# Decoder kernel, delta-rule stage: the "no spike" flag made by VectorE instead of ScalarE, and a write-out of ScalarE put ahead of the beta sigmoid

## The chip, the cores and the metric

The kernel runs on one core of a Trainium2 chip as a single launch. The metric is the device time of that launch in microseconds; a comparison is made between medians of several runs on the same chip. The profile is one execution recorded by the hardware profiler; its own device time stands in the table below beside its span (first to last instruction).

The engines: TensorE (PE for its matmuls, PEld for its weight loads), VectorE (DVE), ScalarE (ACT), GpSimd (POOL) and SyncE (SP), which issues the DMAs. Each engine works through its own list of instructions strictly in program order, and they meet only at semaphores.

## The reference, cut to what matters

Two decoder layers on x of 64 sequences x 64 tokens x 128 channels, all float32: self-attention, cross-attention and a mixture of experts, then a gated delta rule with spiking gates, a gated attention and a second mixture of experts. The change lies in the delta rule:

```python
def step(carry, ins):                       # one token; 8 heads of 64
    s, mem = carry
    qt, kt, vt, dt, at, bt = ins
    mem = DECAY * mem + dt
    spike = (mem > THR)                     # forward value
    mem = mem - spike * THR
    alpha = sigmoid(at + asp * spike)
    beta = sigmoid(bt[..., None] + sum(spike * bsp, -1))
    active = (sum(abs(spike), -1) > 0)      # does the head have any spike?
    alpha = where(active > 0, alpha, 1)
    beta = beta * active
    s = s * alpha[..., None]
    pred = einsum('bhk,bhkv->bhv', kt, s)
    s = s + (beta * kt)[..., None] * (vt - pred)[:, :, None, :]
    out = einsum('bhk,bhkv->bhv', qt, s)
```

## The kernel before, in words

The stages run one after the other with a barrier between them: `attentions`, `sparse_moe0`, `delta_front`, `delta`, `gated`, `sparse_moe1`. The change is in `delta` alone. There the 64 sequences go in NG = 8 groups of 8 sequences (T = 512 columns). The heads are held in pairs, hp = 0 to 3. In place of the scan over tokens, each group of 64 tokens is solved as a triangular system, by doubling over levels.

One loop `for it in range(-2, NG + 1)` is written out by hand on each engine. Block `it` holds three kinds of work, interleaved in a fixed order:

- **core** (it = 0 to 7): the triangular solve of group it. PE makes `products` of six levels into four PSUM banks (`PAIR`), DVE copies them under a mask into `AP` (`masked`, line 2726) and scales keys and queries by the decays (`scale`, lines 2749 and 2751); POOL scales `kr` and the decays. Then come `first_inverse` (DVE, lines 2757 and 2760: an add and a transpose for each hp), the Newton-like steps `ax` and `xw` on PE with their PSUM written out by ACT (`w_out`, line 2477; `x_out`, lines 2483 and 2485), and at the end `values`, `y`, `o`.
- **front** (it = -1 to 6): keys, queries, gates of group it + 1. In it, `f_cb` on PE (lines 2165 and 2167) counts the spikes of each head into rows 64 to 95 of a PSUM bank and writes the logit of beta into rows 96 to 127.
- **tail** (it = 1 to 8): the norm, output projection (`t_wo`, line 2189, on PE; `t_gated`, line 2789, on DVE) and feed-forward of group it - 1.

All front and tail work of PE goes through two PSUM banks `J` in the fixed order `FILLS`; a fill waits until the fill two places before it has been read. The order around the change is: k of hp 2, k of hp 3, `cb`, `wo`, q of hp 0, q of hp 1. So q of hp 0 waits for the readers of `cb` (semaphore `cb_rd`), and q of hp 1 for the reader of `wo`.

The products of a level use the PAIR banks again, and wait for the masked copy of two places before:

```python
def pair_free(g, stage_, hp):
    n = 28 * g + 4 * stage_ + hp
    if stage_ > 0 or hp >= 2:
        pe.wait_ge(s["masked"], n - 1)
```

So products of stage 2, hp 0 wait for the masked copy of stage 1, hp 2; products of stage 2, hp 2 wait for the masked copy of stage 2, hp 0. (Stage = level + 1; `products(it, 1, ...)` is stage 2.)

The flag for "no spike in this head": ACT's `f_cb` makes relu(1 - count) in `au[64:96]` (line 2513), which is 1 or 0; a row of weights of 1e30 turns it into +1e30 in the logit of alpha, and DVE's `f_beta` (line 2845) sets beta to 0 where the flag is not 0. ACT's `f_cb` has two instructions, first the copy of the logit of beta (line 2509), then the relu.

At the end of a block ACT loads the table of Sigmoid (line 2605), does `f_beta` (the sigmoid of beta, line 2537), `w_out(it, 5)`, `f_alpha` (four sigmoids, line 2531), `x_out(it, 5)`. PE does `ax(it, 5)` (lines 2260 and 2269), `f_kr(it + 1, 0)` (line 2151), which waits for DVE's `f_beta`, then `xw(it, 5)` (line 2291). In `ax`, hp 2 waits until `w_out` has read hp 0.

DVE also runs a serial recurrence over the 64 tokens (`membrane`, lines 2772 to 2776) in pieces between its other work.

Of the kernel before, what the change touches and what calls it, by code (L numbers as in the profile page):

```python
# [10 lines left out]
ALU = mybir.AluOpType  # L11
ACT = mybir.ActivationFunctionType
# [14 lines left out]
HDP = HD // 2  # L27
# [32 lines left out]
def build(nc, x, ctxT, ctx_tok, small, const, cmask, cmaskT, lmask, sel, norm_sel, w_self, w_cross, w_moe0, w_delta, w_moe1, b2, out,):  # L60
    with ExitStack() as top:
        stage, runs = [""], [0]

        def sb(name, shape, dt=F32, ctx=top):
            return ctx.enter_context(nc.sbuf_tensor(f"{stage[0]}{name}", shape, dt))
# [1929 lines left out]
        def delta():  # L1995
# [29 lines left out]
            def nth_of(kind, g, j=0):  # L2025
                return PER_GROUP[kind] * g + j + 1

            def body(ctx, s, block):
# [23 lines left out]
                log_eps = sb("log_64_eps", [128, 1], ctx=ctx)  # L2052
                ones = sb("one", [128, 1], ctx=ctx)
                zzT = sb("z_out_t", [128, T], ctx=ctx)
# [380 lines left out]
                def _(act):  # L2435
# [69 lines left out]
                    def f_cb(g):  # L2505
                        act.wait_ge(s["cb_ps"], g + 1)
                        if g >= 1:
                            act.wait_ge(s["kr_ps"], nth_of("kr", g - 1, 3))
                        act.activation(hrows[BETA, :], J[at_fill["cb", g, 0] % 2][96:128, :], ACT.Copy).then_inc(s["logit"], 1)
                        if g >= 1:  # L2510
                            act.wait_ge(s["al_ps"], nth_of("al", g - 1, 3))
                            act.wait_ge(s["beta"], g)
                        act.activation(au[64:96, :], J[at_fill["cb", g, 0] % 2][64:96, :], ACT.Relu, bias=ones[64:96, :], scale=-1.0)\
                            .then_inc(s["cb_rd"], 1)

# [48 lines left out]
                    for it in range(-2, NG + 1):  # L2564
# [40 lines left out]
                        act.preload_act_table(ACT.Sigmoid)  # L2605
                        if front:
                            f_beta(it + 1)
                        if core:
                            w_out(it, 5)
                        if front:  # L2610
                            f_alpha(it + 1)
                        if core:
# [93 lines left out]
                def _(dve):  # L2706
# [129 lines left out]
                    def f_bk(g):  # L2836
                        for j in range(HDP):
                            dve.wait_ge(s["bk_ps"], nth_of("bk", g, j))
                            x_ = kq[:, g % 2, 0, j, :]
                            dve.tensor_tensor(x_, x_, J[at_fill["bk", g, j] % 2][:, :], ALU.mult).then_inc(s["bk_rd"], 1)  # L2840

                    def f_beta(g):
                        dve.wait_ge(s["sigmoid"], g + 1)
                        dve.wait_ge(s["cb_rd"], g + 1)
                        dve.scalar_tensor_tensor(hrows[BETA, :], au[64:96, :], 0.0, hrows[BETA, :], ALU.is_equal, ALU.mult)\  # L2845
                            .then_inc(s["beta"], 1)
# [10 lines left out]
                    for r in (32, 64, 96):  # L2857
                        dve.tensor_copy(nsel[r:r + 16, 0:HDP, :], nsel[0:16, 0:HDP, :])
                    dve.tensor_scalar(wD[64:72, 4, :], nsel[0:8, 0:HDP, :].rearrange("p j d -> p (j d)"), 1e30, None, ALU.mult)
                    dve.memset(ones[:, :], 1.0)  # L2860
                    dve.wait_ge(s["const_set"], 1)
# [19 lines left out]
                    for it in range(-1, NG + 1):  # L2881
# [8 lines left out]
                        if core:  # L2890
                            for hp in range(HDP):
                                masked(it, 1, hp)
                                scale(it, 0, hp)
                            for hp in range(HDP):
                                first_inverse(it, hp)
                        if tail:
                            t_gated(it - 1)
                        if core:
                            for hp in range(HDP):
                                masked(it, 2, hp)  # L2900
                                scale(it, 1, hp)
# [531 lines left out]
```

## Time and profile before

| | |
|---|---|
| runs | 2812.78, 2821.57, 2823.59 us; median 2821.57 |
| profiled execution, its own time | 2812.78 us |
| its span | 2811.0 us |
| stage `delta`, blocks 0 to 7 | from about 1150 to 2300 us of the span |
| a block with core, front and tail | 143 to 147 us |
| PE, DVE, ACT, POOL busy over the span | 83%, 58%, 35%, 26% |

Line numbers are those of the kernel before. In a row of the timeline stand the start, the duration, the engine, the line, the operation with output and inputs, and how many instructions are merged; in brackets the idle time of that engine just before and who ended it. Where merged instructions overlap in the pipeline, the next row may start before the duration is over; steps are then read from start to start.

### The profile page before, as it was taken

Reading aid. Unit: us, or ns where it says so; the run is one execution under the profiler, and the core shown is the slowest. Engines: PE = TensorE matmul, PEld = TensorE weight load, DVE = VectorE, ACT = ScalarE, POOL = GpSimd, SP = SyncE. Lnnn points to the kernel's source line nnn. Section 1 sums busy time; section 2 is a strip of 40 time slices with the busy share of each in tenths; the row PEclk is TensorE's granted clock in tenths of the full one; section 3 lists DMA queues with packets and bytes.
Section 4 is the critical chain, followed back from the end, with each engine's and each line's share of the span. In section 5 each row is a group of like instructions: output and inputs, shape, how many; then the busy total and the mean of one; then the engine's idle time right before and its main releaser. Section 6 shows DMA issues by size and latency. Waiting matters only on the chain. (4 is left out here: it accounts for less than half of the span.)

```text
span 2811.0 us, 74075 instructions
## 1 busy us (share of the span) xinstructions
PE 2325.9 (83%) x31128; PEld 1626.2 (58%) x31167; DVE 1626.6 (58%) x4399; ACT 973.7 (35%) x1918; POOL 730.4 (26%) x852
## 2 busy tenths in 40 slices
PE   7899989999768775889999999999998968947664
PEld 4666666666665531466656565656566737636553
DVE  4454655554463365687777777777755432576334
ACT  3343444343312252344344443343433432311222
POOL 0110101010005472314141414142322200203663
PEclk9897999897759977799999999999998975556776
DMA  4000000000021222000000000000000010010114
GB/s 155 9 1 9 9 9 5 1 1 1 1 72 39 64 87 101 2 3 24 3 25 3 25 3 25 3 25 3 6 3 3 6 58 36 2 30 24 44 43 114
DMA packets 42506, 75.80 MB, mean 27 GB/s; under 512 B 5988, under 2 KB 27244, under 8 KB 39620
## 3 DMA queue, kind: packets, MB, share of 16 engines
q1 hardware_dynamic: 35140, 56.63, 5.9%
q0 software_dynamic: 7040, 14.43, 1.8%
q8 instruction: 252, 4.13, 0.6%
q14 instruction: 74, 0.61, 0.1%
HBM read 46.73 MB, written 24.31 MB: 25 GB/s over the span
## 5 line engine op out<-in xcount | busy, mean ns | idle before, releaser
L2637 POOL TENSOR_TENSOR delta_scaled_beta_k<-delta_scaled_beta_k,delta_decays 128x256 f32<-128x256 f32 x160 | 124.1, 775 | 356.5 <-issue 168.1
L2726 DVE COPY_PREDICATED delta_neg_a_and_p_t<-delta_level_int,bank 128x256 f32<-128x256 uint8 x384 | 179.3, 538 | 59.9 <-PE bank L2245 58.9
L2269 PEld LDWEIGHTS bank<-delta_inverse,delta_neg_a_and_p_t 64*64 64x64 f32 x5120 | 176.4, 145 | 46.7 <-issue 46.7
L2269 PE MATMUL bank<-delta_inverse,delta_neg_a_and_p_t 64*64 64x64 f32 x5120 | 199.1, 232 | 0.0
L683 POOL TENSOR_TENSOR attn_probs<-attn_probs,attn_row_sum 128x512 f32<-128x512 f32 x64 | 65.3, 1042 | 394.6 <-DVE attn_row_sum L766 394.6
L2477 ACT ACTIVATE delta_two_less_ax<-bank 128x512 f32<-128x512 f32 x160 | 94.1, 597 | 205.6 <-PE bank L2269 205.4
L303 PE MATMUL bank<-attn_z_self_t,weights_sb 128*128 128x256 f32 x512 | 150.9, 446 | 15.0 <-DVE attn_cross_values L741 11.4
L2245 PE MATMUL bank<-weights_sb,delta_scaled_beta_k 64*64 64x64 f32 x6144 | 125.8, 224 | 36.9 <-DVE delta_neg_a_and_p_t L2726 31.6
L2245 PEld LDWEIGHTS bank<-weights_sb,delta_scaled_beta_k 64*64 64x64 f32 x6144 | 107.4, 136 | 71.5 <-DVE delta_neg_a_and_p_t L2726 41.9
L312 PE MATMUL bank<-attn_w_value_out,attn_z_self_t 128*64 128x512 f32 x512 | 146.1, 698 | 2.1 <-DVE attn_z_value_out L706 1.4
L2291 PE MATMUL bank<-delta_two_less_ax,delta_inverse_t 64*64 64x64 f32 x4096 | 134.3, 219 | 4.4 <-issue 4.4
L750 DVE TENSOR_REDUCE attn_row_max<-bank 128x8 f32<-128x512 f32 x128 | 82.5, 686 | 91.4 <-PE bank L392 62.0
L303 PEld LDWEIGHTS bank<-attn_z_self_t,weights_sb 128*128 128x128 f32 x512 | 106.0, 219 | 45.1 <-issue 21.5
L2291 PEld LDWEIGHTS bank<-delta_two_less_ax,delta_inverse_t 64*64 64x64 f32 x4096 | 127.9, 136 | 5.6 <-issue 5.5
L2151 PE MATMUL bank<-delta_head_rows,norm_sel 16*128 16x512 f32 x192 | 120.2, 727 | 10.1 <-DVE delta_head_rows L2845 3.6
L2483 ACT ACTIVATE delta_inverse<-bank 128x512 f32<-128x512 f32 x128 | 76.4, 597 | 136.2 <-PE bank L2291 136.2
L574 ACT ACTIVATE attn_z_value_out<-bank 128x512 f32<-128x512 f32 x96 | 57.0, 594 | 169.3 <-PE bank L312 169.3
L2655 POOL TENSOR_TENSOR delta_kq_squared<-weights_sb 128x512 f32<-128x512 f32 x64 | 70.8, 1136 | 123.0 <-PE bank L2146 114.8
L2751 DVE TENSOR_TENSOR weights_sb<-weights_sb,delta_decays 128x512 f32<-128x512 f32 x128 | 98.1, 766 | 0.0
L1392 POOL DMA_INDIRECT moe_z_sorted<-z_rows,moe_take_row x71 | 68.7, 968 | 112.6 <-DVE moe_take_row L1684 91.3
L1543 ACT ACTIVATE moe_hidden<-moe_pre_gelu 128x256 f32<-128x256 f32 x71 | 29.6, 416 | 195.3 <-DVE moe_pre_gelu L1705 115.2
L392 PEld LDWEIGHTS bank<-attn_cross_keys,attn_cross_queries 32*128 32x128 f32 x1024 | 77.9, 235 | 31.3 <-issue 31.2
(536 smaller groups left out, 5226.3 us busy)
## 6 DMA issues: line engine op xcount, KB each, us to landing
delta_drives<-front_drive SPq DMA_DIRECT2D x7, 1024.0 KB, 3.9
weights_sb<-in_w_moe_dram SPq DMA_DIRECT2D x1, 4352.0 KB, 15.4
z_rows<-moe_z_all SPq DMA_DIRECT2D x16, 256.0 KB, 2.3
delta_odd_spikes<-delta_drives SPq DMA_DIRECT2D x4, 1024.0 KB, 5.0
weights_sb<-moe_outs SPq DMA_DIRECT2D x8, 512.0 KB, 7.3
weights_sb<-delta_drives SPq DMA_DIRECT2D x3, 1024.0 KB, 4.9
weights_sb<-in_w_delta_dram SPq DMA_DIRECT2D x1, 2816.0 KB, 9.8
weights_sb<-in_ctx_tok_dram SPq DMA_DIRECT2D x8, 264.0 KB, 5.9
```

The lines of the kernel that those rows point to most:

```text
L303: last = pe.matmul(out_[:, i * 256:(i + 1) * 256], wA[:, 0 if kind == "q" else 1, m * 128:(m + 1) * 128], zA[:, g % 2, :], start=True, sto ...
L312: last = pe.matmul(out_[64 * hh:64 * hh + 64, :], zA[:, g % 2, 64 * b:64 * b + 64], vo[:, hh, 512 * half:512 * half + 512], start=True, st ...
L392: last = pe.matmul(bank[i][:, at:at + S], q4[r, b, 2 * jp:2 * jp + 2, :].rearrange("p j t -> p (j t)"), kB[r, b * S:(b + 1) * S], start=jp ...
L750: dve.tensor_reduce(mx[:, o % 2, h, :], ps[h], AX, ALU.max).then_inc(s["max"], 1)
L2151: return pe.matmul(out_[:, :], nsel[r, j, :], hrows[r, :], start=start, stop=True)
L2245: last = pe.matmul(two[eo][rows(sg), b4 * 64:b4 * 64 + 64], kr[r, hp, t], second(kq[r, g % 2, :, hp, t], c), start=b < 2, stop=True, skip_ ...
L2269: last = pe.matmul(out_[rows(sg), u], AP[rows(sg), hp, eo, b4, 0, :], X[rows(sg), hp, u], start=False, stop=True, skip_group_check=True)
L2291: last = pe.matmul(out_[rows(sg), u], lhsT, rhs, start=b == 0, stop=True, skip_group_check=True)
L2477: act.activation(W[:, hp, :], bank[4 + hp % 2][:, :], ACT.Copy).then_inc(s["w"], 1)
L2637: pool.tensor_tensor(r_[:, :, 0, :], r_[:, :, 0, :], a_[:, :, 1, 0:1].to_broadcast([128, T // (2 * c), c]), ALU.mult)
L2726: last = dve.copy_predicated(second(AP[:, hp, eo, :, :, :].rearrange("p b i n -> p (b i) n"), c), m_, PAIR[hp % 2][eo][:, :].rearrange("p ...
L2751: dve.tensor_tensor(v, v, f.unsqueeze(1).to_broadcast([128, 2, m, c]), ALU.mult).then_inc(s["scaled_kq"], 1)
```

## The change

1. The flag is made by DVE. ACT's relu is gone, and with it the tile `ones`. A new `f_cb` on DVE waits for ACT's copy of the logit, then reads the same PSUM bank and writes 1e30 where the count is 0, else 0. The row of weights that stood at 1e30 is now 1.
2. DVE's `f_cb` is placed in the middle of stage 1 of the core: after the masked copies and scales of hp 0 and 1, ahead of those of hp 2 and 3.
3. `t_gated` on DVE goes ahead of the four `first_inverse`, where it had been behind them.
4. On ACT, `w_out(it, 5)` goes ahead of the sigmoid of beta.

```diff
@@ ACT f_cb @@
                         act.activation(hrows[BETA, :], J[at_fill["cb", g, 0] % 2][96:128, :], ACT.Copy).then_inc(s["logit"], 1)
-                        if g >= 1:
-                            act.wait_ge(s["al_ps"], nth_of("al", g - 1, 3))
-                            act.wait_ge(s["beta"], g)
-                        act.activation(au[64:96, :], J[at_fill["cb", g, 0] % 2][64:96, :], ACT.Relu, bias=ones[64:96, :], scale=-1.0)\
-                            .then_inc(s["cb_rd"], 1)
@@ ACT, end of a block @@
                         act.preload_act_table(ACT.Sigmoid)
+                        if core:
+                            w_out(it, 5)
                         if front:
                             f_beta(it + 1)
-                        if core:
-                            w_out(it, 5)
-                        if front:
                             f_alpha(it + 1)
@@ DVE @@
+                    def f_cb(g):
+                        dve.wait_ge(s["logit"], g + 1)
+                        if g >= 1:
+                            dve.wait_ge(s["al_ps"], nth_of("al", g - 1, 3))
+                        dve.tensor_scalar(au[64:96, :], J[at_fill["cb", g, 0] % 2][64:96, :], 0.0, 1e30, ALU.is_equal, ALU.mult)\
+                            .then_inc(s["cb_rd"], 1)
+
                     def f_beta(g):
                         dve.wait_ge(s["sigmoid"], g + 1)
-                        dve.wait_ge(s["cb_rd"], g + 1)
@@ DVE, before the loop @@
-                    dve.tensor_scalar(wD[64:72, 4, :], nsel[0:8, 0:HDP, :].rearrange("p j d -> p (j d)"), 1e30, None, ALU.mult)
-                    dve.memset(ones[:, :], 1.0)
+                    dve.tensor_copy(wD[64:72, 4, :], nsel[0:8, 0:HDP, :].rearrange("p j d -> p (j d)"))
@@ DVE, in a block @@
                         if core:
-                            for hp in range(HDP):
+                            for hp in (0, 1):
                                 masked(it, 1, hp)
                                 scale(it, 0, hp)
+                        if front:
+                            f_cb(it + 1)
+                        if core:
+                            for hp in (2, 3):
+                                masked(it, 1, hp)
+                                scale(it, 0, hp)
+                        if tail:
+                            t_gated(it - 1)
+                        if core:
                             for hp in range(HDP):
                                 first_inverse(it, hp)
-                        if tail:
-                            t_gated(it - 1)
-                        if core:
                             for hp in range(HDP):
                                 masked(it, 2, hp)
                                 scale(it, 1, hp)
```

## Rows read from the trace of the kernel before

**Rows 1.** The page, busy time, share of the span and instructions of each engine.
```profile
PE 2325.9 (83%) x31128; PEld 1626.2 (58%) x31167; DVE 1626.6 (58%) x4399; ACT 973.7 (35%) x1918; POOL 730.4 (26%) x852
```

**Rows 2.** Windows, one block: PE, PEld, DVE, ACT, POOL busy; clock; DMA share; GB/s.
```profile
1440.00:1583.00 143.00, 131.98 (x2653) 87.99 (x2651) 108.31 (x269) 57.97 (x99) 45.66 (x55) 0.96 0.04 14
```

**Rows 3.** Timeline of PE in block 2, around the spike counts and stage 2.
```profile
1441.23 1.04 PE L2167 MATMUL bank<-group_conv_out,delta_count_and_beta_w 128*32 128x512 f32 x2
...
1445.97 1.16 PE L2245 MATMUL bank<-weights_sb,delta_scaled_beta_k 64*64 64x64 f32 x64
...
1448.98 0.70 PE L2245 MATMUL bank<-weights_sb,delta_scaled_beta_k 64*64 64x64 f32 x32
1449.88 0.70 PE L2245 MATMUL bank<-weights_sb,delta_scaled_beta_k 64*64 64x64 f32 x32 [0.21 <-DVE delta_neg_a_and_p_t L2726]
```

**Rows 4.** Timeline of DVE in block 2, stage 1 to stage 3.
```profile
1432.04 1.28 DVE L2726 COPY_PREDICATED delta_neg_a_and_p_t<-delta_level_int,bank 128x256 f32<-128x256 uint8 x2
...
1435.87 1.31 DVE L2726 COPY_PREDICATED delta_neg_a_and_p_t<-delta_level_int,bank 128x256 f32<-128x256 uint8 x2
...
1440.08 0.68 DVE L2757 TENSOR_TENSOR delta_inverse_t<-delta_neg_a_and_p_t,delta_two_eye 128x512 f32<-128x512 f32 x1
...
1446.22 0.65 DVE L2789 SCALAR_TENSOR_TENSOR weights_sb<-delta_gate,bank 128x512 f32<-128x512 f32 x1
1446.79 0.72 DVE L2726 COPY_PREDICATED delta_neg_a_and_p_t<-delta_level_int,bank 128x256 f32<-128x256 uint8 x1
...
1460.36 0.76 DVE L2726 COPY_PREDICATED delta_neg_a_and_p_t<-delta_level_int,bank 128x256 f32<-128x256 uint8 x2 [1.59 <-PE bank L2245]
```

**Rows 5.** Timeline of ACT in block 2: the logit's copy and the relu.
```profile
1442.31 0.59 ACT L2509 ACTIVATE delta_head_rows<-bank 32x512 f32<-32x512 f32 x1 [3.96 <-PE bank L2167]
1442.92 0.68 ACT L2513 ACTIVATE a_alpha_hidden_and_empty<-bank,delta_one 32x512 f32<-32x512 f32 x1
```

**Rows 6.** Two lines from 1150 us on: durations min/median/max, first and last start.
```profile
L2509 ACT ACTIVATE delta_head_rows<-bank x7: 590/590/591, 1166.2 to 2023.3; 32x512 f32<-32x512 f32 x7
...
L2845 DVE SCALAR_TENSOR_TENSOR delta_head_rows<-a_alpha_hidden_and_empty,delta_head_rows x7: 681/683/683, 1250.7 to 2111.4; 32x512 f32<-32x512 f32 x7
```

**Rows 7.** Timeline of POOL in block 2: the squares of the keys.
```profile
1442.52 4.93 POOL L2655 TENSOR_TENSOR delta_kq_squared<-weights_sb 128x512 f32<-128x512 f32 x4
```

**Rows 8.** Timeline of DVE and PE in block 7, which has no front.
```profile
2163.05 0.68 DVE L2757 TENSOR_TENSOR delta_inverse_t<-delta_neg_a_and_p_t,delta_two_eye 128x512 f32<-128x512 f32 x1
...
2168.36 0.65 DVE L2789 SCALAR_TENSOR_TENSOR weights_sb<-delta_gate,bank 128x512 f32<-128x512 f32 x1
2168.93 0.71 DVE L2726 COPY_PREDICATED delta_neg_a_and_p_t<-delta_level_int,bank 128x256 f32<-128x256 uint8 x1
...
2170.26 1.13 PE L2245 MATMUL bank<-weights_sb,delta_scaled_beta_k 64*64 64x64 f32 x32 [5.05 <-DVE delta_neg_a_and_p_t L2726]
2172.00 1.13 PE L2245 MATMUL bank<-weights_sb,delta_scaled_beta_k 64*64 64x64 f32 x32 [0.61 <-DVE delta_neg_a_and_p_t L2726]
```

**Rows 9.** Windows in block 7 around that wait, columns as in rows 2.
```profile
2169.00:2170.00 1.00, 0.00 (x0) 0.00 (x0) 1.00 (x3) 0.00 (x0) 0.00 (x0) 0.50 0.00 0
2170.00:2175.00 5.00, 4.13 (x91) 3.39 (x93) 5.00 (x10) 0.00 (x0) 2.79 (x5) 0.50 0.02 5
```

**Rows 10.** Timeline of ACT, DVE and PE at the end of block 2.
```profile
1532.68 0.72 ACT L2537 ACTIVATE delta_head_rows<-delta_head_rows,delta_beta_bias 32x512 f32<-32x512 f32 x1
...
1536.99 0.60 ACT L2477 ACTIVATE delta_two_less_ax<-bank 128x512 f32<-128x512 f32 x1 [0.80 <-PE bank L2269]
...
1533.43 0.68 DVE L2845 SCALAR_TENSOR_TENSOR delta_head_rows<-a_alpha_hidden_and_empty,delta_head_rows 32x512 f32<-32x512 f32 x1 [3.06 <-ACT delta_head_rows L2537]
...
1534.07 0.39 PE L2260 MATMUL bank<-delta_two_eye_bf,ident_bf 128*128 128x512 bf16 x1 [0.62 <-ACT delta_two_less_ax L2477]
...
1536.87 1.12 PE L2151 MATMUL bank<-delta_head_rows,norm_sel 16*128 16x512 f32 x2
...
1540.71 0.51 PE L2291 MATMUL bank<-delta_inverse_t,delta_two_less_ax 64*64 64x64 f32 x10 [0.71 <-ACT delta_inverse_t L2485]
```

More of the change, by code:

```diff
@@ L2052, in body @@
                 log_eps = sb("log_64_eps", [128, 1], ctx=ctx)
-                ones = sb("one", [128, 1], ctx=ctx)
                 zzT = sb("z_out_t", [128, T], ctx=ctx)
@@ L2605, in _ @@
                         act.preload_act_table(ACT.Sigmoid)
-                        if front:
-                            f_beta(it + 1)
                         if core:
@@ L2610, in _ @@
                         if front:
+                            f_beta(it + 1)
                             f_alpha(it + 1)
@@ L2890, in _ @@
                         if core:
-                            for hp in range(HDP):
+                            for hp in (0, 1):
                                 masked(it, 1, hp)
                                 scale(it, 0, hp)
-                            for hp in range(HDP):
-                                first_inverse(it, hp)
+                        if front:
[4 more added lines that the diff above has]
+                                scale(it, 0, hp)
                         if tail:
@@ L2898, in _ @@
                         if core:
+                            for hp in range(HDP):
+                                first_inverse(it, hp)
                             for hp in range(HDP):
```

## The prediction

> **What bounds the kernel now.** I read the page's busy times first, then the windows of one block of the delta stage, then the timelines of PE, DVE and ACT side by side at the two places that the change touches. The page shows PE at 83% of the span and nothing else near it [rows 1]. In a block with core, front and tail PE is busy 132 of 143 us, DVE 108, ACT 58 [rows 2]. So PE sets the pace, but it is not alone: the short waits between its groups of products are waits for DVE. At stage 2 PE does the products of hp 0 and 1 at 1445.97 and those of hp 2 at 1448.98 without a wait, and at 1449.88 it waits 0.21 us for the masked copy of hp 1 [rows 3]. That copy belongs to a run in which DVE has no idle time at all from 1432.04 to past 1449: stage 1, four `first_inverse`, `t_gated`, stage 2 [rows 4]. DVE and PE are both just in time there, and what puts DVE back by more than about one microsecond puts PE back. The reader is to see two things in those rows: the masked copy of stage 2, hp 0 starts at 1446.79, and DVE's first idle time after it is 1.59 us before stage 3, a wait for PE. That idle time belongs to a PE that is itself on time, so it gives nothing to a PE that is late.
>
> **Part 1: the wait inside DVE's stage 1.** The new `f_cb` of DVE waits for ACT's copy of the logit. That copy can't be earlier than PE's spike counts: it starts at 1442.31, after 3.96 us in which ACT waits for line 2167, and ends at 1442.90 [rows 5]. PE comes to those counts in the same order as before, and they end at 1442.27 [rows 3]. DVE comes to the place of `f_cb` when it has done hp 0 and 1 of stage 1, at 1435.87 [rows 4]. So DVE stands still for 7.0 us. Queued behind it are the masked copies and scales of hp 2 and 3, `t_gated`, `first_inverse`, and then the masked copies of stage 2, for which PE waits. Step by step for block 2:
> - start of `f_cb` 1442.93, since DVE's `f_beta` starts 0.03 us after the sigmoid that it waits for ends (1532.68 + 0.72, then 1533.43 [rows 10]).
> - its duration is not in the trace. The nearest row is DVE's own `f_beta`, 32 x 512 float32, 0.68 us [rows 6]; the bounds are 0.4 and 0.8. End 1443.6.
> - hp 2 and 3 of stage 1: 3.8 us, as hp 0 and 1 took (1432.04 to 1435.87, with POOL idle at their start, as it will be here; hp 2 and 3 took 4.2 [rows 4]). End 1447.4.
> - `t_gated`: 0.57 from start to start [rows 4]. It reads `wo`, done by 1445.97 when PE goes on [rows 3]. End 1448.0. PE wants its bank for q of hp 1 at about that time too, so moving it ahead of `first_inverse` keeps that where it was and wins nothing.
> - four `first_inverse`: 1440.08 to 1446.22 = 6.14 us, partly beside POOL's squares [rows 4, 7]; in block 7, where no squares are beside them, 5.31 (2163.05 to 2168.36 [rows 8]). The squares wait for POOL's scaling of hp 3, which moves back as well, and so lie beside `first_inverse` again: I take 6.1, with 5.3 as the lower bound. End 1454.1, against 1446.79 before: 7.3 us late.
> - PE starts the products of stage 2, hp 3, 3.07 us after the masked copy of hp 0 starts (2168.93 to 2172.00 in block 7, where PE waits for the same copies [rows 8]): 1457.2 against 1449.88 [rows 3], again 7.3 us late.
>
> From there PE and DVE are late together, so the 7.3 us stay in the block. Seven blocks have both core and front, as the seven copies of line 2509 show [rows 6]: 7 x 7.3 = 51.1 us. PE's own wait is about 6 us long in each.
>
> **Part 2: the clock after that wait.** Block 7 shows such a wait: PE is idle 5.05 us before line 2245 and then takes 1.13 us for 32 matmuls that took 0.70 elsewhere [rows 3, 8]; the granted clock is 0.50 from 2169 to 2175 at least, that is 1.2 in place of 2.4 GHz, some 5 us of it after PE has resumed [rows 9]. Here PE resumes at about 1455.5 with hp 2 and is fed by DVE up to 1457.2; what is left of the 5 us, 3.3 us, is work on the path (products of hp 3, q, alpha) that takes twice as long. Half of 3.3 is 1.6 us per block, 7 x 1.6 = 11.2 us. Bounds: 0, if the clock stays up, and 3.0, if the whole stretch counts.
> The Trainium skill, page TensorE: Matmul & The Clock Gate, section Terms, prices it in another way: the penalty is the whole throttled time times the share of the clock that is missing. By that rule 6 us at half clock cost 3.0 us per block, and the whole sum would end 9.8 us higher. In the rows one of the 6 us is idle time and part of the rest is hidden behind DVE, which is why I keep 1.6; no row separates the two yet.
>
> **Part 3: `w_out` ahead of the sigmoid of beta.** Before, the sigmoid (0.72 us) stands in front of `w_out(5, 0)`, and PE waits 0.62 us for that at 1534.07; later PE waits 0.71 us at 1540.71 because the first `x_out` comes behind `f_alpha` [rows 10]. After, the first wait is gone, and the last `w_out`, which follows `ax`, starts at 1536.99 - 0.62 = 1536.37 and ends at 1536.97. Only then comes the sigmoid (to 1537.7), then DVE's `f_beta`, and PE's `f_kr(0)`, which is in front of all of `xw(5)` in PE's order. PE can start it about 0.15 us after `f_beta` ends: 1537.7 + 0.7 + 0.15 = 1538.5 against 1536.87, 1.6 us late. `f_alpha` is then over before `x_out` is due, so the 0.71 us wait is given back: net +0.9 us per block, 7 x 0.9 = 6.3 us. Bounds: 0.9 if the clock holds, 2.4 with 1.5 us of half clock after a PE wait of 2.3 us. What else waits: DVE sits in `f_beta` some 4.3 us longer, and the rest of `membrane` behind it is later by as much; it had long idle times behind it (DVE's 108 busy of 143 us [rows 2]), so I cost that at nothing; with that cover gone it would be up to 1 us per block.
>
> **Edits at nothing.** ACT saves the relu, 0.68 us in each block [rows 5]. It lies after the logit's copy, and ACT then waits for q, which PE does at about 1447, after `wo`. The bank of `cb` is read by DVE at 1443.6, just as the relu had read it at 1443.6, so `cb_rd` is not earlier. The dropped memset and the copy in place of a multiply are one instruction each ahead of the loop. Block 7, block 8 and the other stages are untouched.
>
> **Sum.** 51.1 + 11.2 + 6.3 = 68.6 us on the profiled execution's 2812.8: 2881. That execution is the fastest of three runs and 8.8 us under their median, so the median after should lie between 2881 and 2890; I say 2885, 2.2% slower.
>
> **The rivals.**
> - A, hidden: DVE's wait is harmless because DVE has room, and only the gain of part 3 is left. DVE's busy share of 58% [rows 1] speaks for it. It would give at most (0.62 + 0.71) x 7 = 9.3 us of gain, 2803 on the profiled time, faster by 0.3% or no change that can be told. Its condition is that the counts are ready when DVE comes to them; they are 6.4 us late, and DVE's next real idle time is behind the copies for which PE waits. To win over 0.5% (14 us) more than these two waits would have to go. Chance of no change 0.04, of a gain 0.02.
> - B, partly taken up: DVE's idle 1.59 us before stage 3 [rows 4] and the clock take nothing: 7 x (7.3 - 1.59) + 6.3 = 46 us, 2859. It needs a PE that catches up behind the wait, and PE is busy 92% of the block. Chance 0.17.
> - C, dearer: each wait costs its whole half-clock stretch. Then it is 7 x (7.3 + 3.0 + 2.4) = 89 us, 2902. Rows 9 speak for it in that the clock does fall, rows 8 against it. Chance 0.15.
> - Forecast: 0.62.
>
> **Range.** From 2855 (case B, `first_inverse` at 5.3) to 2910 (case C on the median of the runs). What a measurement of this kernel can tell from no change is about 0.5%, 14 us. Slower by more than that 0.94, within it 0.04, faster 0.02.
>
> **What would show it.** In the profile after: DVE waits some 7 us for ACT's line 2509 in each of seven blocks, 49 us in all; PE waits some 6 us for DVE before the products of stage 2, hp 2, with the granted clock at 0.50 behind it; the wait of 0.62 us in `ax(5)` is gone and one of about 2.3 us for DVE's `f_beta` stands before `f_kr(0)`; a block takes some 153 us in place of 143. I am wrong if DVE's `f_cb` starts with a short wait (the counts come earlier than I think), or if the block grows by less than 7 us although DVE waits 7 us: then the lateness is made good somewhere between stage 2 and the end of the block.

## The result and the profile after

The changed kernel took 2897.48 us (median of 2903.73, 2898.83, 2896.13 and 2892.11). The kernel before took 2817.18 us on the same chip (median of four). The ratio is 1.028, with a 95% interval of 1.024 to 1.033: 79 us slower, where 68.6 us had been summed up. The profiled executions are further apart, 2903.73 against 2812.78. The stages outside the delta stage take 1578 to 1605 us in the profiled executions of this study, so below I compare the delta stage and single blocks. One more run of the changed kernel took 7392 us; the comparison left it out.

The page after, busy times, answers to [rows 1]: PE's busy time has grown by 36 us with the same number of matmuls, DVE's by 8, ACT's has fallen by 4.
```profile
PE 2361.8 (81%) x31128; PEld 1655.3 (57%) x31167; DVE 1634.3 (56%) x4406; ACT 969.8 (33%) x1910; POOL 732.5 (25%) x852
```
Windows over the delta stage (from its bias matmul to the first of the gated stage), first of the kernel before, then of the changed one. The columns are those of [rows 2].
```profile
1096.90:2307.20 1210.30, 1091.78 (x21224) 718.15 (x21225) 807.61 (x1914) 473.99 (x800) 358.42 (x444) 0.93 0.03 10
```
```profile
1101.70:2398.70 1297.00, 1122.73 (x21224) 739.86 (x21225) 813.63 (x1922) 470.06 (x792) 358.80 (x444) 0.90 0.03 10
```
The stage holds 86.7 of the 91 us between the two profiled executions. PE is busy 31.0 us longer with the same 21,224 matmuls, at a mean clock of 0.90 in place of 0.93, and it is idle 55.8 us longer. So some two thirds of the loss are waits and one third is work at a lower clock.

The two lines of [rows 6] have this answer in the changed kernel's source view: the new `f_cb`, and what DVE waited for ahead of it (total us, number).
```profile
L2839 DVE TENSOR_SCALAR a_alpha_hidden_and_empty<-bank x8: 689/689/689, 1115.4 to 2099.5; 32x512 f32<-32x512 f32 x8
its engine sat idle before it (us, times) until:
  ACT delta_head_rows L2508: 68.3, 8
```
Eight waits; the first lies ahead of the loop's first block with core. The seven in blocks 0 to 6 are 7.82, 8.61, 7.00, 8.64, 10.00, 7.27 and 8.41 us, together 57.8. The longest four (8.41 us and more) are in the four blocks whose granted clock is 0.50 to 0.60 from 9 to 6 us ahead of the logit's copy, so that the counts come later.

DVE's timeline in block 2 after, stage 1 to stage 2, answers to [rows 4]:
```profile
1470.29 0.69 DVE L2839 TENSOR_SCALAR a_alpha_hidden_and_empty<-bank 32x512 f32<-32x512 f32 x1 [7.00 <-ACT delta_head_rows L2508]
...
1474.87 0.67 DVE L2782 SCALAR_TENSOR_TENSOR weights_sb<-delta_gate,bank 128x512 f32<-128x512 f32 x1
1475.47 1.02 DVE L2750 TENSOR_TENSOR delta_inverse_t<-delta_neg_a_and_p_t,delta_two_eye 128x512 f32<-128x512 f32 x1
...
1482.07 0.69 DVE L2719 COPY_PREDICATED delta_neg_a_and_p_t<-delta_level_int,bank 128x256 f32<-128x256 uint8 x1
```
PE's timeline there, from the spike counts on, answers to [rows 3]:
```profile
1468.58 1.04 PE L2166 MATMUL bank<-group_conv_out,delta_count_and_beta_w 128*32 128x512 f32 x2
...
1483.38 1.13 PE L2244 MATMUL bank<-weights_sb,delta_scaled_beta_k 64*64 64x64 f32 x32 [6.64 <-DVE delta_neg_a_and_p_t L2719]
1485.13 1.13 PE L2244 MATMUL bank<-weights_sb,delta_scaled_beta_k 64*64 64x64 f32 x32 [0.62 <-DVE delta_neg_a_and_p_t L2719]
...
1491.27 0.38 PE L2259 MATMUL bank<-delta_two_eye_bf,ident_bf 128*128 128x512 bf16 x1
```
Take the counts as the common clock: they are at 1441.23 before and at 1468.58 after, 27.35 apart. DVE stands 7.00 us in `f_cb`. The masked copy of stage 2, hp 0 then comes at 1482.07 - 27.35 = 1454.7 against 1446.79, 7.9 us late. PE waits 6.64 us for the copies of hp 2, and its 32 matmuls take 1.13 us where they had taken 0.70.

Windows around that wait answer to [rows 9]:
```profile
1474.00:1479.00 5.00, 2.63 (x40) 1.17 (x36) 4.93 (x7) 1.19 (x2) 4.31 (x5) 0.99 0.00 0
1479.00:1482.00 3.00, 0.00 (x0) 0.00 (x0) 2.93 (x5) 0.00 (x0) 3.00 (x3) 0.50 0.00 0
1482.00:1487.00 5.00, 3.00 (x65) 2.38 (x66) 5.00 (x10) 0.00 (x0) 2.64 (x5) 0.50 0.01 3
1487.00:1490.00 3.00, 3.00 (x6) 1.14 (x4) 3.00 (x5) 0.94 (x2) 1.65 (x4) 0.64 0.01 3
```
PE has no matmul from 1479 to 1482 while DVE is busy and the granted clock is 0.50; the clock comes back in the last window. POOL's squares lie beside `first_inverse` again (POOL busy 3 of 3 us).

The end of block 2 after, ACT, DVE and PE, answers to [rows 10]:
```profile
1570.40 0.60 ACT L2476 ACTIVATE delta_two_less_ax<-bank 128x512 f32<-128x512 f32 x1
...
1574.02 0.60 ACT L2476 ACTIVATE delta_two_less_ax<-bank 128x512 f32<-128x512 f32 x1 [0.80 <-PE bank L2268]
1574.64 0.72 ACT L2531 ACTIVATE delta_head_rows<-delta_head_rows,delta_beta_bias 32x512 f32<-32x512 f32 x1
...
1575.39 0.68 DVE L2844 SCALAR_TENSOR_TENSOR delta_head_rows<-a_alpha_hidden_and_empty,delta_head_rows 32x512 f32<-32x512 f32 x1 [7.30 <-ACT delta_head_rows L2531]
...
1576.22 1.09 PE L2150 MATMUL bank<-delta_head_rows,norm_sel 16*128 16x512 f32 x2 [2.25 <-DVE delta_head_rows L2844]
1577.24 3.27 PE L2290 MATMUL bank<-delta_inverse_t,delta_two_less_ax 64*64 64x64 f32 x65
```
Both short waits for ACT are gone, and one of 2.25 us for DVE's `f_beta` stands in their place. The clock falls behind it, and two hp of `xw` take 3.27 us where the same ones had taken 2.08 in the kernel before:
```profile
1537.92 2.08 PE L2291 MATMUL bank<-delta_inverse_t,delta_two_less_ax 64*64 64x64 f32 x64
```

Block 2 from its spike counts to the next ones, first of the kernel before, then of the changed one, answers to [rows 2]:
```profile
1441.23:1584.54 143.31, 132.29 (x2653) 88.12 (x2652) 108.62 (x269) 57.97 (x99) 45.66 (x56) 0.96 0.04 14
```
```profile
1468.58:1626.16 157.58, 138.16 (x2654) 91.27 (x2653) 109.12 (x269) 57.50 (x98) 46.23 (x55) 0.91 0.04 12
```
It is 14.3 us longer. Over blocks 0 to 5 the growth is 8.7 to 14.5 us, 12.0 on average (154.9 in place of 142.8).

Where in the block is that lost? Measured from the counts, PE's first `ax` matmul behind stage 2 comes 9.3 to 10.8 us later than before in each of blocks 0 to 6 (mean 10.1). Between PE's first `ax` of level 5 and `f_kr(0)` another 1.6 us are lost in each (6.3 us before, 7.9 after). From `f_kr(0)` to PE's next work behind `xw(5)` 0.9 us come back where the clock stays up (blocks 1 and 3) and 0.6 us more are lost where it falls (the other five). So the price of parts 1 and 2 is 10.1 us per block and that of part 3, locally, between 0.7 and 2.2. The rest of the spread from block to block comes from half-clock stretches at other places, which both kernels have in some blocks and not in others.

### The profile page after: what moved, and what is told of

It is laid out like the page before. It is cut to its first block and busy times, and to the rows that moved or that the text cites. A ratio compares the mean times of both kernels' runs of the same rounds, so it can differ in the third digit from the quotient of the medians.

```text
span 2901.9 us, 74066 instructions
## 1 busy us (share of the span) xinstructions
PE 2361.8 (81%) x31128; PEld 1655.3 (57%) x31167; DVE 1634.3 (56%) x4406; ACT 969.8 (33%) x1910; POOL 732.5 (25%) x852
## 5 line engine op out<-in xcount | busy, mean ns | idle before, releaser
L2244 PE MATMUL bank<-weights_sb,delta_scaled_beta_k 64*64 64x64 f32 x6144 | 136.1, 234 | 85.6 <-DVE delta_neg_a_and_p_t L2719 79.2
L2244 PEld LDWEIGHTS bank<-weights_sb,delta_scaled_beta_k 64*64 64x64 f32 x6144 | 116.0, 145 | 122.6 <-DVE delta_neg_a_and_p_t L2719 98.1
L2465 ACT ACTIVATE weights_sb<-bank 128x512 f32<-128x512 f32 x64 | 38.1, 597 | 178.2 <-PE bank L2131 178.2
```

What stands on the lines that cost most here:

```text
L2244: last = pe.matmul(two[eo][rows(sg), b4 * 64:b4 * 64 + 64], kr[r, hp, t], second(kq[r, g % 2, :, hp, t], c), start=b < 2, stop=True, skip_ ...
```

## The experiments

Two theories were to be told apart first. Theory 1 (the prediction): DVE's wait in the middle of stage 1 costs most of the time, `w_out` ahead of the sigmoid a little, and the flag's work on DVE nothing. Theory 2: moving ACT's order at the end of the block is as dear as DVE's wait, or the loss is DVE's added work. Ratios are to the kernel before on the same chip, with 95% intervals.

### One part of the change each

**The changed kernel with ACT's old order at the end of the block.**
```
@@ ACT, end of block
                        act.preload_act_table(ACT.Sigmoid)
+                        if front:
+                            f_beta(it + 1)
                         if core:
                             w_out(it, 5)
                         if front:
-                            f_beta(it + 1)
                             f_alpha(it + 1)
```


> The changed kernel with the order on ACT at the end of a block put back (sigmoid of beta ahead of w_out of level 5); the flag stays on DVE in the middle of stage 1. Wait theory: DVE still waits 7 to 10 us for the logit in each of seven blocks and PE's stage 2 is 9 to 11 us late (wait and clock), so +66 to +75 us against the kernel before; only the 0.7 to 2.2 us per block of the moved sigmoid (5 to 15 us) are given back. Rival theory, the end of the block is the main cost: less than +40 us.

Measured 1.0246 (1.0218 to 1.0274), +69.1 us. DVE waits 53.2 us ahead of `f_cb` in the seven blocks. The main cost is the wait in stage 1, as theory 1 has it.

**The kernel before with ACT's new order alone** (the diff above the other way round, on the kernel before).

> The kernel before with only w_out of level 5 put ahead of the sigmoid of beta. Wait theory: PE's waits of 0.62 and 0.71 us go, one of 2.3 us before f_kr(0) comes; net +0.9 us per block where the clock stays at its upper level and +2.2 where it falls, +6 to +15 us in all (0.2 to 0.5%). Rival theory, the end of the block is the main cost: +40 us or more. If the move was a gain: -4 to -9 us.

Measured 1.0058 (1.0035 to 1.0081), +16.3 us. That is just above the expected range, and well above the 6.3 us that the prediction took. In the trace the delta stage is 18.4 us longer, and that of the kernel above 73.1: together 91.5, against 86.7 with both. The two costs add up, within the few us by which single executions differ; neither hides in the other. The source view shows what the move did: how long DVE sat in `f_beta`, and how long PE sat behind it (total, number).
```profile
L2844 DVE SCALAR_TENSOR_TENSOR delta_head_rows<-a_alpha_hidden_and_empty,delta_head_rows x7: 681/682/1094, 1250.6 to 2129.3; 32x512 f32<-32x512 f32 x7
its engine sat idle before it (us, times) until:
  ACT delta_head_rows L2537: 49.4, 7
who waited for it (us, times):
  PE bank L2151: 16.2, 7
```
16.2 / 7 = 2.3 us of PE's wait per block. It replaces 0.62 + 0.71 us, which leaves 1.0 per block. For the other 1.3 the trace shows the clock: in six of the seven blocks it falls behind this wait. In block 2 it does, and PE's next work behind `xw(5)` starts 6.44 us after `f_kr(0)`; in block 3, where it holds, 4.90 us after. In the kernel before it is 5.85, with the wait of 0.71 us in it.

**The changed kernel with the flag put where nothing waits.** `f_cb` and `t_gated` come behind `first_inverse`; ACT's new order is kept.
```
@@ DVE, stage 1
-                            for hp in (0, 1):
+                            for hp in range(HDP):
                                 masked(it, 1, hp)
                                 scale(it, 0, hp)
+                            for hp in range(HDP):
+                                first_inverse(it, hp)
                         if front:
                             f_cb(it + 1)
...
```


> The changed kernel with DVE's f_cb and t_gated behind the four first_inverse; flag on DVE and moved sigmoid both kept. Wait theory: DVE comes to f_cb at about the time the logit is there (0 to 0.5 us of wait), pays 0.7 us for it, and the time is that of the kernel before plus the moved sigmoid plus up to 0.7 us x 7: +6 to +20 us. Rival theory, the flag on DVE itself or its PSUM read is what costs: still +60 us or more.

Measured 1.0085 (1.0055 to 1.0114), +23.9 us, a little above the range. DVE has no wait ahead of `f_cb` any more, and what is left agrees with what ACT's order costs alone within the two intervals (15 to 32 and 10 to 23 us).

**Only the flag's engine changed**: as the last kernel, with ACT's old order too.

> Flag on DVE behind first_inverse, and the order on ACT as before: only the engine of the flag is changed. Wait theory: 0.7 us of DVE work per block in a place where DVE is just in time for PE, 0 to +8 us. Rival theory, the relu taken from ACT is worth something: -3 us or more below the kernel before.

Measured 1.0002 (0.9985 to 1.0019), +0.6 us. DVE's extra instruction, the relu taken off ACT and the other small edits together cost and bring nothing that can be measured (within 5 us either way). Its row in block 2 carries no wait:
```profile
1436.34 0.69 DVE L2840 TENSOR_SCALAR a_alpha_hidden_and_empty<-bank 32x512 f32<-32x512 f32 x1
```

### The same wait in other sizes

**The flag two hp later**: behind stage 1's four hp, ahead of `first_inverse`; ACT's order is the old one.
```
@@ DVE, stage 1 (from the changed kernel)
-                            for hp in (0, 1):
+                            for hp in range(HDP):
                                 masked(it, 1, hp)
                                 scale(it, 0, hp)
                         if front:
                             f_cb(it + 1)
                         if core:
-                            for hp in (2, 3):
-                                masked(it, 1, hp)
-                                scale(it, 0, hp)
+                            for hp in range(HDP):
+                                first_inverse(it, hp)
                         if tail:
                             t_gated(it - 1)
...
```


> A smaller dose of the same wait: flag on DVE behind all four masked copies and scales of stage 1 but ahead of first_inverse, t_gated behind it, order on ACT as before. Wait theory: DVE comes there at 1440.1 in block 2 and the logit is there at 1442.9, so DVE waits 2.8 us (not 7.0), stage 2 is 3.5 to 4 us late, the clock costs 0 to 1.5 us: +25 to +39 us. Rival theory, any flag on DVE ahead of first_inverse costs the same because it breaks the run of DVE: +65 us.

Measured 1.0092 (1.0058 to 1.0126), +25.9 us. DVE's waits are 3 to 4 us now:
```profile
1297.09 0.69 DVE L2840 TENSOR_SCALAR a_alpha_hidden_and_empty<-bank 32x512 f32<-32x512 f32 x1 [2.76 <-ACT delta_head_rows L2508]
...
1448.33 0.69 DVE L2840 TENSOR_SCALAR a_alpha_hidden_and_empty<-bank 32x512 f32<-32x512 f32 x1 [4.18 <-ACT delta_head_rows L2508]
```

**The kernel before with only `t_gated` ahead of `first_inverse`.** Nothing of the flag or of ACT's order is changed. If a wait on DVE at this place is what costs, a wait for another producer must cost the same.
```
@@ DVE (on the kernel before)
                                 masked(it, 1, hp)
                                 scale(it, 0, hp)
-                            for hp in range(HDP):
-                                first_inverse(it, hp)
                         if tail:
                             t_gated(it - 1)
                         if core:
+                            for hp in range(HDP):
+                                first_inverse(it, hp)
```


> The kernel before with only t_gated put ahead of the four first_inverse. Wait theory: DVE comes there at 1440.1 in block 2 and PE's output projection is done at 1446.0, so DVE waits 5.9 us in blocks 1 to 6 (about 1 us in block 7), stage 2 is as much late, and with 1 to 2 us for the clock it is +40 to +50 us. In the changed kernel this wait is hidden behind the one for the logit. Rival theory, DVE's room takes it up: within 10 us of the kernel before.

Measured 1.0175 (1.0123 to 1.0227), +49.2 us. DVE waits for PE's `wo` in blocks 1 to 7: 5.92, 7.32, 7.51, 7.53, 8.34, 7.53 and 1.37 us, 45.5 in all; the kernel before waits 2.9 us there. DVE and then PE in block 2:
```profile
1452.56 0.69 DVE L2789 SCALAR_TENSOR_TENSOR weights_sb<-delta_gate,bank 128x512 f32<-128x512 f32 x1 [7.32 <-PE bank L2189]
...
1459.78 0.75 PE L2245 MATMUL bank<-weights_sb,delta_scaled_beta_k 64*64 64x64 f32 x32 [4.25 <-DVE delta_neg_a_and_p_t L2726]
```
In the changed kernel `t_gated` stands at the same place and waits for nothing (1474.87 above), since DVE is already 7 us late when it comes to it. So the two moves don't add up: the second uses the lateness that the first made.

| kernel | DVE's wait at the moved instruction, all blocks | time over before |
|---|---|---|
| flag behind `first_inverse`, old ACT order | 0 | +0.6 |
| flag behind hp 3, old ACT order | 25.6 | +25.9 |
| `t_gated` moved alone | 45.5 | +49.2 |
| flag behind hp 1, old ACT order | 53.2 | +69.1 |

Each microsecond in which DVE stands there comes out as 1.0 to 1.3 us of time, whatever DVE waits for.

### The clock's part

The question left was what the half clock behind the waits costs. The means was to fill PE's wait with matmuls into a bank whose content nothing reads, so that PE is not idle there.

**Six fillers ahead of stage 2, hp 2, in the changed kernel.**
```
@@ PE, stage 2
+                        if core and front:
+                            if it >= 1:
+                                pe.wait_ge(s["u"], 4 * it)
+                            for _ in range(6):
+                                pe.matmul(bank[4][:, :], IDENT, h[:, it % 3, :], start=True, stop=True, ...)
                         if core:
                             products(it, 1, 2, 3)
```


> The changed kernel, with six extra matmuls of 128 x 512 (about 5.8 us at the upper clock, results not used) on PE in each block where it waits for DVE ahead of the products of stage 2, hp 2. They take the place of idle time, so only the clock changes: it should stay at its upper level there. Own estimate of the clock's part, 1.6 us per block: 10 to 15 us less than the changed kernel, +65 to +70 us against the kernel before. By the whole throttled time, 3.0 us per block: 20 us less or more. If the clock has no part in it: no change or a little slower than the changed kernel.

Measured 1.0286 (1.0256 to 1.0316), +80.4 us: missed, no gain. It tells little about the clock, since PE was still idle 1.46 and 1.04 us there and the clock was 0.66 from 1480 to 1485:
```profile
1479.12 0.71 PE L2244 MATMUL bank<-weights_sb,delta_scaled_beta_k 64*64 64x64 f32 x32 [1.46 <-DVE delta_neg_a_and_p_t L2724]
...
1480.87 1.14 PE L2244 MATMUL bank<-weights_sb,delta_scaled_beta_k 64*64 64x64 f32 x32 [1.04 <-DVE delta_neg_a_and_p_t L2724]
```

**Seven fillers ahead of hp 2 and one ahead of hp 3.**
```
@@ PE, stage 2 (as above, with)
+                            for _ in range(7):
...
-                            products(it, 1, 2, 3)
+                            products(it, 1, 2)
+                        if core and front:
+                            pe.matmul(bank[4][:, :], IDENT, h[:, it % 3, :], start=True, stop=True, ...)
+                        if core:
+                            products(it, 1, 3)
```


> The changed kernel with seven extra matmuls ahead of the products of stage 2, hp 2, and one more ahead of those of hp 3, so that PE has under 0.6 us of idle time there (with six it still had 1.46 and 1.04 us, and the clock fell). If the clock stays up here, PE comes to ax(1) about 1.5 us earlier per block, and the time is 10 us under the changed kernel. If it falls all the same, idle time isn't what brings it down, and the time is that of the changed kernel or up to 5 us above.

Measured 1.0278 (1.0238 to 1.0318), +77.9 us: the expected 10 us are not seen, but the intervals of this ratio and of the changed kernel's are 11 to 13 us to either side, so the medians neither show nor exclude them. Locally it did what was wanted. First the windows of block 2 over the wait and the stretch behind it, then PE's rows:
```profile
1457.00:1462.00 5.00, 4.71 (x11) 1.73 (x10) 4.90 (x8) 0.00 (x0) 4.25 (x3) 1.00 0.00 0
1462.00:1470.00 8.00, 7.66 (x108) 3.90 (x108) 7.96 (x16) 1.33 (x3) 5.03 (x8) 1.00 0.00 1
```
```profile
1447.54 1.05 PE L2166 MATMUL bank<-group_conv_out,delta_count_and_beta_w 128*32 128x512 f32 x2
...
1468.35 0.38 PE L2259 MATMUL bank<-delta_two_eye_bf,ident_bf 128*128 128x512 bf16 x1
```
The clock stays at 1.00, and the first `ax` matmul comes 20.8 us behind the counts, against 22.7 in the changed kernel. Over blocks 1 to 6 the delay against the kernel before is 7.9 us where it had been 9.3 to 10.8. So the half clock costs 1.4 to 2.9 us per block there, some 2.1, and DVE's lateness the other 7.9. That saves 12.7 us in the six blocks; the delta stage as a whole is only 7.4 us shorter (1289.6 against 1297.0), so part of it is lost again elsewhere in the block.

**Two fillers in PE's wait ahead of `f_kr(0)`**, on the kernel before with ACT's new order.
```
@@ PE, end of block
+                        if core and front:
+                            pe.wait_ge(s["masked"], 28 * (it + 1))
+                            for _ in range(2):
+                                pe.matmul(bank[0][:, :], IDENT, h[:, it % 3, :], start=True, stop=True, ...)
```


> The kernel before with only w_out of level 5 ahead of the sigmoid, and two extra matmuls of 128 x 512 (about 1.9 us at the upper clock, results not used) in PE's wait ahead of f_kr(0). If the fall of the clock after that wait is what makes the move cost 2.3 us per block where its waits alone give 0.9, the time goes down to +5 to +9 us over the kernel before (from +16), and less half-clock time stands at the end of the blocks. If the waits alone cost it, it stays at +16.

Measured 1.0066 (1.0043 to 1.0089), +18.5 us: missed, the same as without fillers. PE's wait for `f_beta` is nearly gone (from the source view of that instruction; it was 16.2):
```profile
who waited for it (us, times):
  PE bank L2151: 2.8, 7
```
Behind it the clock stays up and 0.9 us come back as they should, but in blocks 0 to 3 the stretch a little later takes 1.5 us longer than in the kernel before. The clock falls there, some 12 to 20 us behind `f_kr(0)`, where it had held in the kernel before: the loss has moved. Why it falls there instead is not settled; I have no experiment that holds it up over a whole block.

### The other way round: what ACT's order can bring

If waits at this place cost what they measure, then the waits of 0.62 and 0.71 us, and one of 2.69 us for ACT's `w_out` of the stage before, should be worth taking away, without the 2.25 us that the change paid for it.

**`w_out` and `x_out` in pieces, between the activations of the next block**, on the kernel before. `w_out` of level 3 goes ahead of the load of ACT's silu table.
```
@@ ACT
+                            w_out(it, 5, 0)
                         if front:
                             f_beta(it + 1)
                         if core:
-                            w_out(it, 5)
+                            w_out(it, 5, 1, 2, 3)
                         if front:
-                            f_alpha(it + 1)
+                            f_alpha(it + 1, 0, 1)
                         if core:
-                            x_out(it, 5)
+                            x_out(it, 5, 0, 1)
+                        if front:
+                            f_alpha(it + 1, 2, 3)
+                        if core:
+                            x_out(it, 5, 2, 3)
...
-                            f_nrm(it + 1)
-                        act.preload_act_table(ACT.Silu)
+                            f_nrm(it + 1, core)
...
-                            w_out(it, 3)
+                            w_out(it, 3, *((2, 3) if front else ()))
+                        act.preload_act_table(ACT.Silu)
```
The first two hp of `w_out` of level 3 are issued inside `f_nrm`, between its last activations.

> A version that goes the other way, from the kernel before: flag on ACT; at the end of a block only w_out of hp 0 is ahead of the sigmoid of beta, and two of the four sigmoids of alpha go behind the first two x_out; and in the norm of the keys w_out of level 3, hp 0 and 1, are set between the logarithms and exponentials, the table of Silu is loaded behind w_out. Wait theory: PE's waits of 0.62, 0.71 and 2.69 us per block go, with 0 to 1.5 us of clock: 7 x (4.0 to 5.5) = -28 to -38 us. Rival theory, PE's waits for ACT are taken up elsewhere: within 10 us of the kernel before.

Measured 0.9928 (0.9904 to 0.9953), 20.2 us faster (13 to 27): less than expected. The row of the kernel before and the rows of this one, PE and DVE at the end of that stage in block 2:
```profile
1493.30 0.61 PE L2260 MATMUL bank<-delta_two_eye_bf,ident_bf 128*128 128x512 bf16 x1 [2.69 <-ACT delta_two_less_ax L2477]
```
```profile
1486.39 0.23 DVE L2786 SCALAR_TENSOR_TENSOR delta_membrane<-weights_sb 128x32 f32<-128x32 f32 x1
1486.65 0.69 DVE L2828 TENSOR_TENSOR delta_kq_squared<-delta_silu_or_square,bank 128x512 f32<-128x512 f32 x1
1487.25 0.75 DVE L2736 COPY_PREDICATED delta_neg_a_and_p_t<-delta_level_int,bank 128x256 f32<-128x256 uint8 x2
...
1488.06 1.13 PE L2245 MATMUL bank<-weights_sb,delta_scaled_beta_k 64*64 64x64 f32 x32 [3.45 <-DVE delta_neg_a_and_p_t L2736]
```
The waits for ACT's `w_out` (22.6 us in the kernel before) are gone, but PE now comes to stage 5 sooner than DVE, which is still in a piece of `membrane`. PE's waits for the masked copies of the levels went from 31.6 to 47.7 us over the delta stage. In the profiled executions that stage is only 8.3 us shorter (1202.0 against 1210.3); where the rest of the 20 us comes from is not shown.

**The same with `membrane` cut anew**, so that less of it lies ahead of stage 5. The numbers are tokens; the last piece comes behind DVE's `f_kr(1)`.
```
@@ DVE, the pieces of membrane at their places in the block
-                            membrane(it + 2, 0, 26)
+                            membrane(it + 2, 0, 20)
...
-                            membrane(it + 2, 26, 40)
+                            membrane(it + 2, 20, 34)
...
-                            membrane(it + 2, 40, 50)
+                            membrane(it + 2, 34, 44)
...
-                            membrane(it + 2, 50, 57)
+                            membrane(it + 2, 44, 51)
...
-                            membrane(it + 2, 57, S)
+                            membrane(it + 2, 51, 58)
...
+                            membrane(it + 2, 58, S)
```


> The version with split write-outs, in which PE's wait of 2.69 us for ACT went and one of 3.5 to 3.7 us for DVE's masked copies of stage 5 came, since 26 tokens of membrane stand ahead of them. Here six tokens of each piece go to the next piece, the last six behind f_kr(1), where DVE was idle 5.4 us. Wait theory: about 3.1 us less ahead of stage 5 in six blocks, nothing lost at the end: -35 to -45 us against the kernel before. If DVE's work is simply moved in front of another wait: -15 to -25 us, as without it.

Measured 0.9917 (0.9886 to 0.9948), 23.3 us faster: the second of the two cases, work that is moved in front of another wait. PE's waits for the masked copies fell from 47.7 to 31.1 us, yet the ratio is that of the last kernel within the intervals. The delta stage of this one, windows:
```profile
1090.90:2281.60 1190.70, 1097.28 (x21224) 723.98 (x21224) 806.83 (x1914) 475.28 (x800) 368.09 (x444) 0.93 0.03 10
```
Against the kernel before, PE is idle 25.1 us less, but busy 5.5 us longer with the same matmuls. These two are the best kernels of the study, some 0.8% faster than the kernel before.

## Why the prediction came out as it did

2885 was said and 2897 measured, and 79 us (67 to 92) where the sum had 68.6. The direction, the place and the cause of the loss are as forecast. The total by itself doesn't tell the forecast from rival C (89 us), since the interval holds both; the single parts do, step by step:

- **DVE's wait (7.0 us in block 2): measured 7.00**, but 7.0 to 10.0 in the others, 57.8 us in place of 49. I carried block 2 to all seven. Blocks with a half-clock stretch just ahead of the counts bring the counts later.
- **Lateness at stage 2 (7.3 us): measured 7.9.** `first_inverse` took 6.6 us from start to start (1475.47 to 1482.07) where I took 6.1; its first add took 1.02 us in place of 0.68. The flag took 0.69 where I took 0.68. PE's wait of 6.64 us is the "some 6 us" said.
- **Clock behind that wait (1.6 us per block): some 2.1, within the bounds of 0 and 3.0.** The half clock lasts longer than I took it: ten us in block 2, of which some six come after PE has resumed. The Trainium skill, page TensorE: Matmul & The Clock Gate, section Terms, puts the penalty at the throttled time times the missing share of the clock. The prediction made 3.0 us of that from six throttled us. The windows above have 0.50 for 8 us and 0.64 for 3 us, so by that rule it is 5.1 us in block 2, and 1.9 were measured there (9.8 late, and 7.9 with the clock held up). The measurement decides; in 4.4 of the ten us PE is idle anyway. That the throttled time has a price of its own the trace shows too: one third of the loss is PE's work at a lower clock.
- **The sum of both (62.3 us): +69.1 measured** with ACT's order undone (61 to 77).
- **`w_out` ahead of the sigmoid (0.9 us per block, 6.3 us): this is the term that was sized wrong.** Alone it costs 16.3 us (10 to 23), 2.3 per block. The wait itself was right, 2.25 us against 2.3, and so was PE's lateness of 1.6 us at `f_kr(0)`. What failed is the choice of the bound at which the clock holds. It falls behind the wait in five of the seven blocks of the changed kernel, among them block 2, as the two hp of `xw` show (3.27 against 2.08 us), and in six of seven with ACT's order alone. The bound for that case, 2.4, is what was measured; the value that I took is not.
- **The edits at nothing: +0.6 us** (5 us either way), with the flag on DVE where it needs no wait. Confirmed.
- **That `t_gated` ahead of `first_inverse` wins nothing** fits the trace, where it carries no wait, but no run moved it back by itself. Alone in the old order it costs 49 us, which I had not seen: it is free only behind the other wait.
- **The signs**: the vanished 0.62 us wait, the new one ahead of `f_kr(0)` and the clock of 0.50 are all in the trace. A block was to take 153 us in place of 143, ten more; it takes 12.0 more on average, and 14.3 more in block 2, so here too the growth was put too low.
- **The range**: its lower end, case B with `first_inverse` at 5.3, adds up to 2853.5 and not 2855, which changes nothing here.

Of the rivals, A (hidden) is refuted: DVE's busy share of 58% hid nothing, though room was there on the average. B (partly taken up) is refuted for part 1, since the loss per block was above 7.3 us, never below. C (each wait costs its whole half-clock stretch, 89 us) was right on part 3 (2.4 against 2.3 us per block). On the clock of part 1 the measured 2.1 lies between the forecast's 1.6 and C's 3.0. At 79 the total lies halfway between the two: the forecast named the main cost rightly and put each of its three parts somewhat too low.

What stays open is where the clock falls once PE is kept busy in one of its waits. Twice the local loss went away, and all or part of it came back at other places of the block.

## What to carry to other kernels

An engine works its list strictly in order, so the place of an instruction that waits for another engine matters more than its length: a flag of 0.69 us cost 10 us per block at one place and nothing some 10 us of work later. Before moving one, read from the trace when its producer ends and when the engine comes to the new place; if the producer is later, everything behind it is late by the difference, and it is dear when the engine that sets the pace waits for one of these. When a short wait of the bounding engine is taken away, look for the partner that was just in time for the old pace: it is the next wait.

## What the runs showed of the hardware

- PE's granted clock fell to 0.50, the lower of its levels, 1.2 GHz, not only in waits of 5 to 7 us, but also behind waits of 2.25 us, in five of seven blocks.
- Matmuls that fill a wait keep the clock at 1.00 there (7.7 of 8 us busy in the window behind it), and save 1.4 to 2.9 us locally, yet of three kernels with fillers none was measurably faster than its partner without them; for two of them a gain of 10 us lies within the intervals.
